# Four more products on TensorE between the second gate product and the first value product

### What does this kernel compute?

```python
delta = softplus(delta_r @ W_dt + b_dt)
deltaA = exp(delta[..., None] * A)
dBu = delta[..., None] * Bm[:, :, None, :] * u[..., None]
def step(h, inp):
    dA_t, dBu_t, C_t = inp
    h = dA_t * h + dBu_t
    return (h, einsum('bdn,bn->bd', h, C_t))
...
for e in range(E):
    out = out + combine[:, e:e + 1] * _swiglu(xf, expert_gate_w[e], expert_down_w[e])
...
def _swiglu(x, gate_w, down_w):
    y, g = split(x @ gate_w, 2, axis=-1)
    return silu(g) * y @ down_w
```

### What was edited?

Behind the second gate product TensorE waits until the positive part of batch 2 has been read (`zpos_done` at 3, which the z products of batch 3 have waited for before), and then makes four fp32 products of 128x512. They go into bank 5 (`SUM`), from weights and rows that are in place, and nobody reads them; the first product of `sums(0)` starts that bank anew. No other engine's list changes.

```diff
+WARM = 4
...
         gate(0)
         T["last_z"]()
         gate(1)
+        pe.wait_ge(T["zpos_done"], BATCH - 1)
+        for k in range(WARM):
+            nc.tensor.matmul(bank[:, SUM, :], T["gate_g"][:, k, :], xs(0), start=True, stop=True)
         value(0)
         spread_b(2)
         gate(2)
```

### What does the profiler show before the change?

One profiled execution on the slowest core, in us unless ns is written; L12 is line 12 of the kernel. 1 busy time (PEld: TensorE's weight loads), 2 busy tenths in 40 slices (PEclk: granted clock), 3 DMA queues, 4 the chain that ended last, 5 costly groups with the idle time before them and its releaser, 6 DMA issues.

```text
span 560.3 us, 8043 instructions
## 1 busy us (share of the span) xinstructions
PE 516.8 (92%) x2712; PEld 232.7 (42%) x2712; DVE 461.5 (82%) x659; ACT 334.7 (60%) x492; POOL 314.9 (56%) x338
## 2 busy tenths in 40 slices
PE   2999869999999999999999998998879999999985
PEld 1533223323333333333333333455556665656643
DVE  6298497999999999999999997887877868878731
ACT  2448895758666647656477721551247776767773
POOL 2000047899999997989799896469632212112210
PEclk9999659999999999999999999999999999999999
DMA  8320963343444638244532215639533314233000
GB/s 254 141 78 20 312 233 117 132 151 126 148 140 153 223 129 259 89 147 155 175 114 95 67 56 109 147 120 197 188 111 72 88 48 105 68 87 76 18 23 19
DMA packets 46974, 69.93 MB, mean 125 GB/s; under 512 B 5579, under 2 KB 23987, under 8 KB 46355
## 3 DMA queue, kind: packets, MB, share of 16 engines
q1 hardware_dynamic: 46774, 69.33, 40.4%
q0 software_dynamic: 160, 0.10, 0.1%
HBM read 57.09 MB, written 11.93 MB: 123 GB/s over the span
## 4 chain that ended last, share of the span: by engine, by line
PE 56%; DVE 20%; issue 11%; ACT 8%; POOL 3%; DMA 1%; SPq 0%; DVEq 0%; POOLq 0%; ACTq 0%
PE bank L594 7%; PE bank L605 7%; PE bank L1235 6%; PE bank L618 6%; PE bank L1218 6%; PE bank L1175 5%; DVE bank L826 4%; PE bank L582 3%; DVE rowmax L1535 3%; PE bank L633 3%; DVE h L836 3%; PE bank L1150 2%; POOL hC L877 2%; ACT probs L1402 1%; PE bank L1132 1%
## 5 line engine op out<-in xcount | busy, mean ns | idle before, releaser
L877 POOL TENSOR_TENSOR hC<-h,c_rep 128x1024 f32<-128x1024 f32 x64 | 151.1, 2361 | 83.8 <-DVE h L836 82.0
L836 DVE TENSOR_TENSOR_SCAN h<-dA,bank 128x1024 f32<-128x1024 f32 x64 | 146.3, 2286 | 2.0
L1535 DVE TENSOR_REDUCE rowmax<-bank 128x1 f32<-128x384 f32 (+3 forms) x176 | 104.6, 637 | 27.8 <-PE bank L1175 27.4
L735 ACT ACTIVATE dA<-delta_rep,A 128x512 f32<-128x512 f32 (+1 forms) x128 | 81.6, 710 | 22.6 <-DVE h L836 22.4
L883 POOL TENSOR_TENSOR ffn_rows<-ffn_rows,w_rep 128x512 f32<-128x512 f32 x64 | 81.4, 1272 | 9.1 <-DVE ffn_rows L811 5.4
L1402 ACT ACTIVATE probs<-bank 128x896 f32<-128x896 f32 x64 | 59.0, 921 | 35.1 <-PE bank L1218 34.1
L745 ACT ACTIVATE silu_g<-bank 128x512 f32<-128x512 f32 x68 | 38.9, 596 | 66.9 <-PE bank L594 66.8
L826 DVE TENSOR_TENSOR bank<-du_rep,bank 128x1024 f32<-128x1024 f32 x64 | 78.1, 1221 | 0.2
L605 PE MATMUL bank<-xnP,gate_v 128*128 128x512 f32 x128 | 68.8, 620 | 6.7 <-DVE last_du L330 4.5
L594 PE MATMUL bank<-xnP,gate_g 128*128 128x512 f32 x128 | 70.3, 635 | 1.5 <-ACT silu_g L745 1.5
L618 PE MATMUL bank<-ffn_rows,down 128*128 128x512 f32 x128 | 68.5, 617 | 0.0
(11 more groups left out here) (172 smaller groups left out, 737.1 us busy)
## 6 DMA issues: line engine op xcount, KB each, us to landing
w_rep<-comb_dram SPq DMA_DIRECT2D x64, 256.0 KB, 3.2
delta_rep<-delta_dram SPq DMA_DIRECT2D x32, 256.0 KB, 3.9
du_rep<-du_dram SPq DMA_DIRECT2D x32, 256.0 KB, 3.7
c_rep<-c_dram SPq DMA_DIRECT2D x16, 256.0 KB, 3.4
q_rows<-q_stack SPq DMA_DIRECT2D x32, 96.0 KB
k_rows<-k_stack SPq DMA_DIRECT2D x32, 96.0 KB
q_free<-q_stack SPq DMA_DIRECT2D x32, 96.0 KB
q_stack<-qk_parts SPq DMA_DIRECT2D x4, 384.0 KB, 3.4
```

The lines of the kernel that those rows point to most:

```text
L735: ins = nc.scalar.activation(dA[:, n % A_SLOTS, g, g:], delta_rep[:, r % REP_SLOTS, g, g:], ACT.Exp, scale=scale)
L836: nc.vector.tensor_tensor_scan(row(h[:, n % 2]), row(dA[:, n % A_SLOTS]), row(bank[:, DBU:DBU + 2, :]), 0.0, ALU.mult, ALU.add).then_inc(s ...
L877: nc.gpsimd.tensor_tensor(hC[:, n % C_SLOTS], h[:, n % 2], c_rep[:, q, :].unsqueeze(1).to_broadcast([P, 2, SEQ]), ALU.mult).then_inc(hC_do ...
L1535: nc.vector.reduce_max(rowmax[:, t % 2, i, heads[0]:heads[-1] + 1], src, AX_X).then_inc(max_done, 1)
```

### How long did it take before?

| | before |
|---|---|
| median of 3 runs | 562.08 us (561.04 to 562.23) |
| profiled execution: its own time | 562.35 us |
| profiled execution: span | 560.3 us |
| TensorE busy (products) | 516.8 us, 92% |
| VectorE busy | 461.5 us, 82% |
| ScalarE busy | 334.7 us, 60% |
| GpSimd busy | 314.9 us, 56% |
| mean granted clock of TensorE | 0.978 |

### What did the forecast say?

ScalarE's decays, table load and first silu, to about 87.12 us, were taken to bound the next gate product, leaving 0.45 us: 562.08 - 0.45, about 561.6 us. Predicted 561.7 us, range 560.8 to 565.0 us.

### Did it help?

The kernel became slower, by about 0.5%.

What follows compares the result with a forecast made beforehand.

Steps and rivals of the forecast that it cites:

- the likeliest case: Whole kernel: time within 0.2% of before, chance 0.49; the prediction was 561.7 us.
- the rival that the prediction named: Holes near 85 to 89 us: clock falls, gate, spread and value run at 1.2 GHz; 564.6 us, slower 0.38.
- the clock rises early: During the four added products: rise near 75 to 76 us, products end near 77.3 us, first value product 0.8 us late.
- The prediction's own working: TensorE before the loop's value products: clock rises after 7 to 9 us of unbroken work, counted from 69.9 us.
- the earlier clock wins next to nothing in itself: First value product, spread and two gates: about 4 us instead of 8, but the next gate starts only 0.45 us earlier.
- The 0.45 us that I kept as a gain: Gate product at 87.57 us: starts 0.45 us earlier, after ScalarE's silu at about 87.12 us; kept to the end.
- the full clock outlives the holes: Holes of about 2 us before the third value product and 1.3 us before the waiting gate: full clock expected to last.
- one row: Late in the loop, 334.65 to 338.07 us: full clock outlived one hole with TensorE busy 1.75 us.

### Why was the prediction right or wrong?

The forecast was 561.7 us, 0.4 us below the 562.08 us known then, no change that can be measured; the kernel became slower by 0.5% (563.71 against 560.77 us, interval 0.32% to 0.67%). The median lies within the stated range of 560.8 to 565.0 us, but the likeliest case, no change, is not what happened; the rival that the prediction named, slower at 564.6 us, is.

**The main cause.** With the products in the wait, TensorE reaches 2.4 GHz earlier, gets through its next products in half the time, and then stands idle: for VectorE's scan and for ScalarE's silu. In these holes or shortly behind them the clock falls again, and this time the slow products lie behind the silu, where VectorE waits for them. In the profiled execution TensorE worked 1.29 us in the 3.43 us ahead of the waiting gate product; the clock fell at 87.67 us for 3.41 us, and the stretch from that gate product to the fifth time that VectorE multiplies hidden rows (the end of the loop's opening) took 11.31 us instead of 9.51. Three more kernels separate this from the rest of the change; their ratios are against 29 other runs of the kernel before, with a median of 561.98 us. With two products in place of four, nothing was held up any more, the holes stayed, and the kernel still took 1.0044 of before (1.0022 to 1.0065). With four products of 32 columns, with which the clock rose no earlier than before (at 86.0 us, before at 85.5), it took 0.9987 (0.9970 to 1.0005). With the change and three more products in the holes it took 1.0005 (0.9984 to 1.0027), and in its trace the clock stayed at 1.00 through the stretch, which took 9.62 us. The runs of that last kernel spread from 559.22 to 564.02 us, so a part of the loss may be left in some of them.

**Right: the clock rises early.** The prediction had the rise near 75 to 76 us and the end of the four products at 77.3 us in the time of the trace of before, 3.4 to 4.4 and 5.7 us behind VectorE's first dBu, with which the loop begins. With the change the clock rose 4.9 us behind it (at 74.0 us) and the products ended 7.0 us behind it, so the first value product was held up by 2.1 us and not by 0.8. None of that reaches the end, since the gate product behind it is bound to ScalarE. That the rise came in time at all was in part luck. The prediction's own working, 7 to 9 us of unbroken work from 69.9 us, gives 76.9 to 78.9 us, and that premise doesn't hold either: in the trace of the change TensorE worked at 1.2 GHz for 13.65 us without a break before the clock rose.

**Right: the earlier clock wins next to nothing in itself.** The prediction said that the products it speeds up are hidden, since the next gate product needs a silu that ScalarE reaches only after its decays and a table load. In all five traces that gate product starts 15.6 to 16.1 us behind VectorE's first dBu, whatever TensorE did ahead of it: 15.95 us before, 15.96 us with the change. The 0.45 us that I kept as a gain is 0.33 us: counted from the start of ScalarE's decays the gate product comes 9.42 us behind it with the change and 9.75 us before. In the profiled execution of the change even this can't be seen, because ScalarE had to wait for earlier products there; with two products, 15.62 us, it can. That ScalarE's list is the limit is read from the traces; a kernel with a shorter one wasn't tried.

**Wrong: the likeliest case.** The step that failed is the judgement that the full clock outlives the holes. I had foreseen both of them (about 2 and 1.3 us; in the traces 0.59 and 1.55, and 1.56 and 1.51), and took comfort from one row, a late stretch in which TensorE was busy 1.75 of 3.42 us and kept its clock. That row has one hole, of 1.67 us, and a full product on either side. Here there are two holes, with 1.29 us of work in the 3.43 us ahead of the waiting gate product, and behind it a product that spreads B and contracts only 16 rows; the clock fell for 3.41 us with four products and for over 9 us with two. The prediction said itself that two holes close together are more than its row shows, and still gave slower only 0.38. That the holes matter is shown by filling them; which of their differences from that row brings the clock down was not tested and stays open.

**The size of the rival.** I took three products at 2 us instead of 1, 3 us, less 0.45, 2.5 us above the 562.08 us of three runs. That the sum of 564.6 us comes near the measured 563.71 is in part chance, since the 20 runs of before have 560.77. The traces show a loss of half the time that the clock was low: 3.41 us low and 1.80 us lost with four products, 9.06 us low and 4.51 us lost with two. Neither is the typical run: the trace with four products is of an execution of 562.08 us, while its runs go from 561.74 to 567.95, and that with two is of one of 566.56 us, while its runs go from 561.49 to 566.67. The medians put the loss of the change at 2.9 us against the 20 runs of before and at 1.7 us against the 29. The Trainium skill, "TensorE: Matmul & The Clock Gate", section "Terms", prices the time below full clock at its share of missing pulses, which is one half at 1.2 GHz; both traces agree, for work that nothing hides. In the trace of before, 8.7 us of low clock ahead of the silu cost at most the 0.33 us that two added products won back.

### What carries over to other kernels?

Ask first whether the slow products are on the path: low clock that ends before another engine's result arrives was as good as free here, and to speed that work up turned slow work into idle time. The clock fell in or shortly behind that idle time, so look at where the engine will stand next and what lies behind that stand; in this kernel 8.7 us of low clock cost at most 0.33 us ahead of the silu, and low clock behind it cost half its length. When work is added to keep the clock up, it has to last until the engine's real work is dense again, not only through the first wait.

### What did the runs show of the hardware that was not expected?

The clock of TensorE also falls without any idle time. In the trace of before it rose at 65 us, and fell again at 68.4 us though the engine was busy throughout:

```profile
61.75:65.00 3.25, 3.25 (x5) 0.58 (x4) 1.41 (x2) 3.10 (x4) 0.00 (x0) 0.50 0.95 306
65.00:68.40 3.40, 3.40 (x8) 1.20 (x8) 1.68 (x2) 3.37 (x5) 0.00 (x0) 1.00 1.01 324
68.40:72.00 3.60, 3.60 (x5) 0.55 (x3) 3.53 (x5) 3.59 (x6) 0.00 (x0) 0.50 1.06 405
```

What it did from 65 to 68.4 us was one full gate product, and around it products that contract only 16 rows (B's spread) and 8 rows (z). Ahead of the fall at 87.67 us in the trace of the change, too, stood such a product of 16 rows (at 86.14 us). Whether the few rows have to do with it, no run here shows: none changed the rows of a product.

It can also stay low under unbroken work for longer than the 9.0 us that the trace of before had shown (76.5 to 85.5 us). With the change TensorE had no idle time from 57.37 us on, and yet the clock, at 0.50 from 60.35 us, rose only at 74.00 us:

```profile
60.35:74.00 13.65, 13.65 (x16) 4.09 (x15) 11.08 (x12) 13.29 (x17) 1.25 (x1) 0.50 0.97 332
74.00:76.11 2.11, 2.11 (x7) 0.91 (x6) 2.08 (x2) 2.08 (x3) 1.11 (x1) 1.00 0.61 235
```
